# A decoder's routed linear layer by seven half-size products over pairs, with smaller edits in its sparse MLP and its local attention

**Profiler page.** How to read it: one execution, slowest core, us unless ns; L and a number is a source line. 1 busy time by engine, 2 the same in 40 slices (tenths; PEclk the granted TensorE clock), 3 DMA queues, 4 the chain that set the end, 5 groups by cost and what they waited for, 6 DMA issues and landing times. The chain is left out here.

```text
span 4633.9 us, 60126 instructions
## 1 busy us (share of the span) xinstructions
PE 4190.0 (90%) x19346; PEld 2357.5 (51%) x19346; DVE 2764.8 (60%) x6191; ACT 1842.1 (40%) x3523; POOL 498.7 (11%) x434
## 2 busy tenths in 40 slices
PE   8999997988896999698679999999999897997998
PEld 4555553666563555365345556565656443443444
DVE  4454544666665444248688687868687706886222
ACT  3343433555552111026466464646465503332000
POOL 0000000000002455410001010101101000000111
PEclk9999998999997999899889999999999998999999
DMA  3010101111113333587266869696968544443211
GB/s 133 28 41 27 41 23 45 52 56 56 53 41 112 119 152 152 207 294 243 93 212 225 275 206 305 196 305 203 300 202 290 178 166 130 152 138 122 106 68 68
DMA packets 167932, 673.39 MB, mean 145 GB/s; under 512 B 19857, under 2 KB 21778, under 8 KB 165650
## 3 DMA queue, kind: packets, MB, share of 16 engines
q1 hardware_dynamic: 167698, 670.36, 42.5%
HBM read 572.24 MB, written 72.88 MB: 139 GB/s over the span
## 5 line engine op out<-in xcount | busy, mean ns | idle before, releaser
L2266 PE MATMUL g_ps<-g_ring,g_xT 128*128 128x344 f32 x3584 | 1060.8, 458 | 72.1 <-ACT g_u L2153 19.6
L2266 PEld LDWEIGHTS g_ps<-g_ring,g_xT 128*128 128x128 f32 x3584 | 685.2, 192 | 439.4 <-issue 34.4
L2337 PE MATMUL g_ps<-g_ring,g_sT 128*128 128x512 f32 (+1 forms) x1408 | 610.7, 593 | 2.8 <-ACTq L2184 1.8
L2171 ACT ACTIVATE g_spare_act<-g_high,g_small 128x1504 bf16<-128x1504 uint16 x256 | 394.3, 1541 | 252.3 <-DVE g_small L1965 194.8
L2171 ACT ACTIVATE g_spare_act<-g_low,g_small 128x1504 bf16<-128x1504 uint16 x256 | 394.2, 1541 | 127.0 <-DVE g_small L1965 116.6
L2337 PEld LDWEIGHTS g_ps<-g_ring,g_sT 128*128 128x128 f32 (+1 forms) x1408 | 265.0, 190 | 336.3 <-issue 330.6
L1938 DVE TENSOR_SCALAR_CACHE_REDUCE g_spare<-g_low,g_small 128x1248 uint16<-128x1248 uint16 x256 | 376.8, 1509 | 15.6 <-issue 5.7
L1938 DVE TENSOR_SCALAR_CACHE_REDUCE g_spare<-g_high,g_small 128x1248 uint16<-128x1248 uint16 x256 | 376.4, 1508 | 2.5
L593 PE MATMUL a_ps<-a_wqkv,a_xT 128*128 128x512 f32 x768 | 338.1, 594 | 0.0
L1997 DVE TENSOR_TENSOR g_u<-g_u,g_ps 128x344 f32<-128x344 f32 x276 | 138.4, 510 | 218.1 <-PE g_ps L2266 196.0
L529 ACT ACTIVATE a_probs<-a_ps,a_nmax 128x128 f32<-128x128 f32 x512 | 181.3, 366 | 215.8 <-DVE a_nmax L438 207.6
(11 more groups left out here) (271 smaller groups left out, 5639.6 us busy)
## 6 DMA issues: line engine op xcount, KB each, us to landing
g_ring<-w_sums SPq DMA_DIRECT2D x256, 688.0 KB, 5.1
g_ring<-in_w_gu SPq DMA_DIRECT2D x192, 688.0 KB, 5.2
g_ring<-in_w_down SPq DMA_DIRECT2D x160, 512.0 KB, 3.7
m_blocks<-in_w_gu SPq DMA_DIRECT2D x16, 1376.0 KB, 8.4
w_sums<-m_blocks SPq DMA_DIRECT2D x32, 688.0 KB, 3.7
c_vf<-c_vf SPq DMA_DIRECT2D x64, 256.0 KB, 3.8
a_xn<-in_x SPq DMA_DIRECT2D x16, 512.0 KB, 4.0
a_xr<-in_x SPq DMA_DIRECT2D x16, 512.0 KB, 3.5
```

What stands on the lines that cost most here:

```text
L2171: nc.scalar.activation(spare_act[:, p, :], keys[:, p, DVE_COLS:I], ACT.Sign, scale=-1.0, bias=trial[:, p:p + 1], accum_out=signs[:, p:p + 1])
L2266: last = nc.tensor.matmul(PS[:, bank, 0:WIDE], xT[:, half, a, c, :], ring[:, slot, c * WIDE:(c + 1) * WIDE], start=(c == 0), stop=(c == HC ...
L2337: last = nc.tensor.matmul(PS[:, 2 * p + own, :], sT[0:q, p, c, :], ring[0:q, slot, h * BANK:(h + 1) * BANK], start=(c == 0), stop=(c == le ...
```

**Timings so far.**

| What | Value |
|---|---|
| time of the profiled execution | 4636.07 us |
| its span | 4633.9 us, granted TensorE clock 0.961 |
| TensorE (PE) busy over the span | 4190.0 us (90%) |
| VectorE (DVE), ScalarE (ACT), GpSimd (POOL) busy | 2764.8, 1842.1, 498.7 us |
| PE in the routed layer | from 4286.9 us to about 4627 us |
| PE idle ahead of the routed layer's first transpose | 18.9 us, ended by a DMA |
| base weights of the routed layer: two loads of 2048 KB | 14.8 us each to landing (median) |
| GpSimd, bias of both batches in the routed layer | 4.65 us for two operations of 128x1024 |
| PE idle at the start of local attention | 13.8 us (for GpSimd's set-up), then 5.2 us (for VectorE) |

**Reference program.**

```python
# 2: local attention: per batch, 8 heads of 16 channels, a window of 16 positions over 1024, softmax(q.k) v, output product
x = x + _L0_xattn_ref(_layernorm(x), ctx_4096, Wq, bq, Wk, bk, Wv, bv, Wo, bo)
...
# 4: sparse MLP (I = 2752)
s = silu(x @ w_gate.T)
s[the half of each row that is smallest in magnitude] = 0
y = (s * (x @ w_up.T)) @ w_down.T
...
# 6: routed linear: 8 experts of rank 16
base_out = einsum("bsd,od->bso", x, W_base) + b_base          # 1024 x 1024
weights = sparsemax(einsum("bsd,ed->bse", x, W_router) + b_router)
h = einsum("bsd,edr->bser", x, lora_A)
return base_out + einsum("bser,bse,ero->bso", h, weights, lora_B)
```

**Patch.** In the routed layer a pair is the unit: X is 256x1024 and W 1024x1024, each cut in four blocks. VectorE makes four combinations of W's blocks once; for each pair GpSimd makes four sums of X's blocks; seven products of 128x512 by 512x512 (4 instructions of the source each, 28 a pair) replace eight (32 a pair), and VectorE, ScalarE and GpSimd combine the results (u1, u2, u3) into the residual tile. The next pair is turned and its low-rank product made inside the current pair. In the sparse MLP the second pair's x is turned after two of the four steps of the first gate pass instead of after it, and the first pair's search does three counts ahead of the second pair's gate steps. In local attention the multiplication by the reciprocal sums is done in halves, the first x load and norm come ahead of the constants, and only the margins of the padded tiles are set to zero.

Local attention:

```diff
             def _(sp):
-                sp.dma_start(ident[:, :], eye).then_inc(loaded, 16)
+                open_slots(sp, x_tile + c_tile + norm.landed)
+                norm.load_one(sp, 0, 0)
                 sp.dma_start(w[:, :, :], w_x).then_inc(loaded, 16)
                 sp.dma_start(bias[:, :], b_x).then_inc(loaded, 16)
                 sp.dma_start(par[:, :], parity).then_inc(loaded, 16)
+                sp.dma_start(ident[:, :], eye).then_inc(loaded, 16)
+                sp.dma_start(mask[:, :], band).then_inc(loaded, 16)
                 sp.dma_start(vrow[:, :], v_row).then_inc(loaded, 16)
-                sp.dma_start(mask[:, :], band).then_inc(loaded, 16)
...
                 def load_ctx(it, p):
                     sp.wait_ge(c_tile[p].free, c_tile[p].turn(it))
                     sp.dma_start(cpad[:, p, LEFT:LEFT + D], rows(ctx_in, it, p)).then_inc(c_tile[p].full, 16)
 
-                norm.load_one(sp, 0, 0)
+                load_ctx(0, 0)
                 norm.load_one(sp, 0, 1)
-                sp.wait_ge(made, 2)
-                load_ctx(0, 0)
                 load_ctx(0, 1)
...
             def _(pool):
-                pool.memset(cpad[:, :, :], 0.0).then_inc(made, 1)
                 pool.memset(norm.nhalf[:, :], -0.5).then_inc(made, 1)
-                pool.memset(kpad[:, :, :], 0.0).then_inc(made, 1)
+                for padded in (cpad, kpad):
+                    pool.memset(padded[:, :, 0:LEFT], 0.0).then_inc(made, 1)
+                    pool.memset(padded[:, :, LEFT + D:PADDED], 0.0).then_inc(made, 1)
                 pool.memset(ones[:, :], 1.0).then_inc(made, 1)
                 pool.wait_ge(loaded, LOADS)
...
-                v.wait_ge(made, 10)
-                norm.vector(v, 0)
+                norm.stats_one(v, 0, 0)
+                norm.apply_one(v, 0, 0)
+                v.wait_ge(made, MADE)
...
                 def divided(b, p):
 
                     v.wait_ge(rsum_ready, b + 1)
-                    whole = o[:, p, :, :, :].rearrange("p i e q -> p (i e q)")
-                    nc.vector.tensor_tensor(whole, whole, rsum[:, p, :, :].rearrange("p i n -> p (i n)"), ALU.mult)
-                    v.drain().then_inc(o_ready, 1)
+                    for h in range(2):
+                        part = o[:, p, 8 * h:8 * (h + 1), :, :].rearrange("p i e q -> p (i e q)")
+                        nc.vector.tensor_tensor(part, part, rsum[:, p, 2 * h:2 * h + 2, :].rearrange("p i n -> p (i n)"),
+                                                ALU.mult).then_inc(o_ready, 1)
...
 
                 second_queries(0, 0, project_at("q1", None, 0, False))
+                norm.stats_one(v, 0, 1)
+                norm.apply_one(v, 0, 1)
...
                     if i == 0 and not is_first(b, 2):
-                        act.wait_ge(o_ready, b - 1)
+                        act.wait_ge(o_ready, 2 * (b - 1))
                     act.wait_ge(full[total], total_turn)
                     nc.scalar.activation(rsum[:, p, i, :], PS[:, total, :], ACT.Copy).then_inc(free[total], 1)
...
                 def outputs(b, p, where):
-                    pe.wait_ge(o_ready, b + 1)
                     for h, (bank, turn_) in enumerate(where):
+                        pe.wait_ge(o_ready, 2 * b + (h + 1))
                         pe.wait_ge(free[bank], turn_)
                         for e in range(2):
                             done = nc.tensor.matmul(PS[:, bank, :], wo[:, e, :], o[:, p, 8 * h:8 * (h + 1), e, :],
```

Sparse MLP:

```diff
 
+SECOND_TURNED = 2
+COUNTS_FIRST = 3
 COUNTS_EARLY = 28
 COUNTS_BEHIND_FIRST = 17
...
                     if first:
+                        some(COUNTS_FIRST)
                         for q in range(STEPS):
                             gate_step(1, 1, q, lambda at: some(1))
                         for q in range(STEPS):
...
-                def x_taken(j, half):
+                def x_taken(j, half, bank=4):
                     for n, to in enumerate((A11, A12, A21, A22)):
                         act.wait_ge(x_turned, 4 * j + (n + 1))
-                        nc.scalar.activation(xT[:, half, to, :, :], PS[:, 4 + n, :].rearrange("p (c t) -> p c t", c=HC),
+                        nc.scalar.activation(xT[:, half, to, :, :], PS[:, bank + n, :].rearrange("p (c t) -> p c t", c=HC),
                                              ACT.Copy).then_inc(xT_ready, 1)
...
                 for q in range(STEPS):
                     gate_p1(0, q)
                     silu(0, 0, q)
-                x_taken(1, 1)
+                    if q == SECOND_TURNED - 1:
+                        x_taken(1, 1, 0)
 
...
                     if left:
                         for q in range(STEPS):
-                            if not (first or second) and q == 0:
-                                some(1)
+                            if q == 0 and not second:
+                                some(COUNTS_FIRST if first else 1)
                             gate_p1(j + 1, q)
                             some(3)
                             silu(j + 1, 1 - half, q)
...
-                def turn_x(j, first=None):
+                def turn_x(j, bank=4, start=False):
 
                     for n in range(4):
                         p, i = n // 2, n % 2
                         if i == 0:
                             pe.wait_ge(norm.ready[p], j + 1)
-                        if not (isinstance(j, int) and j == 0):
-                            if first is None:
-                                pe.wait_ge(sT_ready, len(TURNS) * (j - 2) + (EARLY + n + 1))
-                            else:
-                                pe.wait_ge(gate_taken, NT * STEPS)
+                        if not start:
+                            pe.wait_ge(sT_ready, len(TURNS) * (j - 2) + (EARLY + n + 1))
                         for c in range(4 * i, 4 * i + 4):
-                            last = nc.tensor.transpose(PS[:, 4 + n, (c % 4) * P:(c % 4 + 1) * P],
+                            last = nc.tensor.transpose(PS[:, bank + n, (c % 4) * P:(c % 4 + 1) * P],
                                                        norm.xn[:, p, c * P:(c + 1) * P], ident[:, :])
                         last.then_inc(x_turned, 1)
...
                             bank_free(j, m - 4, gate_first, gate_taken)
+                        elif isinstance(j, int) and j == 1:
+                            bank_free(0, LOADS_W - 4 + m, gate_first, gate_taken)
                         product(half, m // NP, m % NP, gate_load(j, m), gate_full)
+                        if isinstance(j, int) and j == 0 and m == NP * SECOND_TURNED - 1:
+                            turn_x(1, 0, start=True)
 
...
                 pe.wait_ge(loaded, 16)
-                turn_x(0)
+                turn_x(0, start=True)
                 gate(0, 0)
-                turn_x(1, first=True)
 
```

Routed layer:

```diff
+
+RX11, RX12, RX21, RX22, RXS1, RXS2, RXS3, RXS4 = range(8)
+RB11, RB21, RB22, RB12, RT1, RT2, RT4 = range(7)
+RT3 = RB12
+Q1, Q6, Q7, Q5, Q2, Q4, Q3, Q22 = range(8)
+R_PRODUCTS = [(RX11, RB11), (RXS2, RT2), (RXS3, RT3), (RXS1, RT1), (RX12, RB21), (RX22, RT4), (RXS4, RB22)]
+R_BANKS = [4, 5, 6, 7, 4, 5, 6, 7]
+R_RAISED = {Q2: (0, 0), Q4: (1, 0), Q3: (0, 1), Q22: (1, 1)}
+R_TU2, R_TU3, R_TV, R_T11, R_T21, R_T12, R_T22 = range(1, 8)
+R_TAKES = 7
+R_SUMS_NEEDED = {Q6: 2, Q7: 3, Q3: 4}
+R_MADE_NEEDED = {Q6: 2, Q7: 3, Q4: 4}
+
+
+def each_step_one_ahead(engine, body):
+
+    body(0, 0, 2)
+    with engine.Fori(0, PAIRS // 2 - 2) as i:
+        body(i * 2 + 1, 1, 2)
+        body(i * 2 + 2, 0, 2)
+    body(PAIRS - 3, 1, 2)
+    body(PAIRS - 2, 0, 1)
+    body(PAIRS - 1, 1, 0)
 
...
+                residual(0, 0)
+                sp.dma_start(bb[:, :], b_base.to_broadcast([P, D])).then_inc(bb_loaded, 16)
+                sp.dma_start(wlb[:, :], w_lb).then_inc(wlb_loaded, 16)
+                norm.load(sp, 1)
+
+                def body(j, odd, left):
+                    if left == 2:
+                        norm.load(sp, j + 2)
+                    if not is_first(j):
+                        store(j - 1, 1 - odd)
+                        if left:
+                            sp.wait_ge(stored[1 - odd], ((j - 1) // 2 + 1) * 32 if isinstance(j, int)
+                                       else (j - 1 - (1 - odd)) * 16 + 32)
+                    if left:
+                        residual(j + 1, 1 - odd)
+
+                each_step_one_ahead(sp, body)
+                store(PAIRS - 1, 1)
+                for s in stored:
...
+                def x_sums(j, odd):
+                    a = [xT[:, odd, n, :, :] for n in range(8)]
+                    pool.wait_ge(xT_ready, 4 * (j + 1))
+                    nc.gpsimd.tensor_tensor(a[RXS1], a[RX21], a[RX22], ALU.add).then_inc(xs_ready, 1)
+                    pool.drain()
+                    nc.gpsimd.tensor_tensor(a[RXS2], a[RXS1], a[RX11], ALU.subtract).then_inc(xs_ready, 1)
+                    nc.gpsimd.tensor_tensor(a[RXS3], a[RX11], a[RX21], ALU.subtract).then_inc(xs_ready, 1)
```

(233 more changed lines are left out.)

129 lines of the change are left out of this document (35 added, 94 removed).

**Effect.** Faster: a run takes 1.6% less time than it did.

After the change the kernel takes 4550.59 us (median of four, 4545.31 to 4551.21), against 4616.06 us before in the same comparison (4611.54 to 4619.35): a ratio of 0.9842, 95% interval 0.9817 to 0.9867, faster by 65.5 us in the medians. The profiled execution took 4550.19 us and its span is 4548.4 us at a granted clock of 0.962. The profiled execution of before took 4636.07 us, about 20 us more than its median, so the two traces differ by 86 us. Which part of this is the change has to be sorted out first.

What follows compares the result with a forecast made beforehand. The routed layer before was taken as bound by TensorE in a chain of its own. Savings of 57 (routed layer), 11 and 4 (local attention) and 10 (sparse MLP) sum to 82 us less, 4534 us, range 4508 to 4562.

Steps and rivals of the forecast that it cites:

- The forecast of 57 us: Routed layer as a whole: 62 us less over eight pairs, less 5 us given back by the first pair.
- The routed layer's pair: Routed layer, TensorE: 28 base products for 32 and less idle time; 35 us a pair for 42.7, 62 over eight.
- the forecast's counter-case: Routed layer: the combining chain (VectorE, GpSimd, bank) holds TensorE about 12 us a pair, 96 in all, 4630 us; called unlikely.
- the forecast of 14: Routed layer, GpSimd: eight added half-size operations beside its bias work, about 14 us in each 35, so not the limit.
- How the idle time went: Routed layer: copies fall beside base products, so most of the roughly 2 us of idle time a batch goes.
- The routed layer's start: First pair's second product waits for weight blocks and combinations, second pair's x is queued behind all weights; 5 us charged.
- Local attention: TensorE's 14 waits, 23.7 us in all, are for the multiplication now halved; about 1 us a batch goes, 11 us less.
- The start: Local attention's start: x loaded and normed ahead of the constants gives 4 us.
- the 15 us forecast for this layer: Local attention: 11 us from the halved multiplication and 4 us from the start.
- The sparse MLP: Three counts fill VectorE's wait of up to 16.2 us, gate products start a few us sooner; 10 us less.

**Why the prediction was right in sum, and where its steps missed.**

The prediction was 82 us less, 4534 us; measured were 65.5 us less in the medians, and 73 us by the ratio of 0.9842 (61 to 84). The main cause of the gain is the routed layer. With that layer alone changed the kernel took 58 us less (ratio 0.9874), and its stage went from 358.8 to between 300.3 and 301.5 us in three traces. The forecast of 57 us for it came out, but by misses that cancel: the pairs gave 65 us instead of 62, the gap ahead of the layer 3 us that were not forecast, and the start took back 11 us instead of 5.

**The routed layer's pair: right in cause, near in size.** The forecast was 35 us a pair for 42.7, from twice the longer of two unequal batches. A pair really took 42.27 us, and it is 34.0 to 34.3 now: 8.2 us less instead of 7.7. Putting an eighth product of the same size back into every pair cost 26 us (327.6 against 301.5 us of the stage), so 26 of the 58 us are the one product in eight. With that eighth product the stage was still 31 us shorter than before (358.8 to 327.6), mostly by idle time of TensorE that is gone. In the old layer TensorE stood still 3.76 us a pair: 0.77 us in every batch for the copy of x, 0.22 ahead of the turning of h, 0.42 for the copy of h, and between batches 0.70 and 0.24 us by turns. The new pair has 0.50 us of idle time, 3.3 us less, which is 26 us over eight pairs. The other engines did not become the limit, and no row of the pair shows TensorE waiting for a bank, where the forecast's counter-case had put 12 us a pair. GpSimd works 16 of 34 us; the forecast of 14 left out its 1.4 us for the norm.

**How the idle time went: half right.** The prediction gave it to the copies falling beside base products. For h that stands in the trace: its copy lies behind a base product. For x it hardly matters. With the next pair's transposes and low-rank product after the last product of the current pair, the stage was only 3.8 us longer. Taking two batches at once already leaves one stop for the copies of x where there were two, and the turning of h stands between products in either order. The pauses for h and between batches are gone in both orders. Which of them goes by the drains (points where the program lets an engine finish) and which by the order was not tried.

**The routed layer's start: mis-sized.** I charged 5 us. TensorE's part of the stage is 285.7 us (4254.2 to 4539.9), and eight pairs at 34.1 are 272.8, so the start costs 12.9 us. Before, that part was 340.0 us and eight pairs were 338.2, so 1.8 us were there already, and the change took back 11 us. The first gates wait on VectorE behind the combinations of W, and then run beside GpSimd's first bias. In the trace of after:

```profile
4254.24 4.01 PE L3019 MATMUL r_ps<-r_ident,r_xn 128*128 128x128 f32 x16 [15.70 <-DVE r_xn L95]
4259.03 6.12 PE L3030 MATMUL r_ps<-r_wa,r_xT 128*128 128x136 f32 x32 [0.78 <-ACT r_xT L2987]
...
4267.00 3.35 DVE L2951 TENSOR_TENSOR r_wb<-r_wb 128x2048 f32<-128x2048 f32 x1
...
4271.06 4.64 POOL L2873 TENSOR_TENSOR r_xr<-r_xr,r_bb 128x1024 f32<-128x1024 f32 x2 [2.86 <-DMA r_bb<-in_b_base]
4271.13 4.99 DVE L2913 TENSOR_TENSOR r_runs<-r_runs 128x8 f32<-128x8 f32 x6
...
4277.61 0.69 PE L3037 MATMUL r_ps<-r_ident,r_h 128*128 128x128 f32 x2 [5.59 <-DVE r_h L2927]
```

Six operations of 8 columns, 0.88 us in a later pair (4328.74), take 4.99 us here, and TensorE waits 5.6 us for h. The rest is mainly the first pair's transposes and low-rank product, at a granted clock of 0.57 in the first 11 us (4254 to 4265; 6.12 us for a low-rank product that takes 3.87 later), and a wait of 1.2 us for the second pair's norm.

The gap ahead of the layer, which the prediction left out, is 3.2 us shorter. Before, TensorE's first transpose waited for all constants, the last of them the router's bias:

```profile
4286.95 1.97 PE L183 MATMUL r_ps<-r_ident,r_xn 128*128 128x128 f32 x8 [18.90 <-DMA r_br<-in_b_router]
```

Now it waits for the identity and the first norm alone, 15.70 us. The wait was 15.7 to 15.9 us in all five traces with the new layer, and 18.9 to 20.3 us in the three with the old.

**Local attention: the step that failed.** The prediction read the 14 waits of up to 1.72 us ahead of TensorE's output products as waits for the multiplication by the reciprocal sums, and expected 11 us from doing it in halves. With the multiplication made whole again the 14 waits were 1.7 us each against 1.5 with the halves, and the kernel took no longer (ratio 0.9841 against 0.9842, a comparison that leaves 18 us to either side, so the waits decide). The waits were for the products' bank, freed by a copy that VectorE starts 2.0 us after the multiplication has ended. The halves give 3.7 us in these waits and in the last one. The start gives another 3 us (idle time of 13.8 and 5.2 us before, 15.1 and 1.0 after), not 4. With local attention alone changed the kernel took 2 us less by the ratio (0.9995, between 8 less and 3 more), so the 15 us forecast for this layer lie outside the interval. The rows themselves held the warning: the waits name the copy (L866), not the multiplication (L874).

**The sparse MLP: right in size, and its two causes were not told apart.** Forecast were 10 us from filling the 16.2 us in which VectorE waited with three counts of the search, and from starting the second pair sooner. The wait for the first pair's search fell from 52.7 to 41.2 us, the stage from 1889.5 to 1878.6 us. VectorE makes the three counts in 11.4 us where it used to wait, about what the search gains. But the counts and the earlier transposes were changed together. With this stage alone changed the kernel took 12 to 27 us less.

The stages thus give 57, 7 and 11 us, 75 in all, against 73 by the ratio and 65.5 by the medians. The 86 us between the two traces have 8.6 us in a layer that the change doesn't touch and some 6 us in local attention that its edits don't explain. The times don't hold them: with local attention alone changed the trace had both, and the kernel took only 2 us less. Whether the new local attention makes the short form of that untouched layer (477 us, against 485 to 489) more frequent stays open. The four traces with the multiplication in halves have it and the four with it whole do not, but the measured times show no gain of that size.

**What to carry to other kernels.**

A stage in which TensorE stops after every transpose, copy and drain can win as much by a new order (here two batches as one unit, without stops for the copies) as by dropping one product in eight: here 31 and 26 us. Count both before choosing, by the idle time in a period and by the period's products. Before halving an operation that a wait seems to end, read which instruction the row names and follow the queue between the two: an operation that stands ahead of the releaser in the same engine's queue is paid in full, in halves or whole. Take the length of a period from the start of one to the start of the next of the same kind, as two halves of it need not be equal. And before reading a difference of two traces as the change's, compare the stages that it doesn't touch.

**What the runs showed of the hardware.**

GpSimd and VectorE hold each other up, and a shift of 2 us decides how much. The layer behind local attention is the same code in all kernels. It was 485 to 489 us long in the three traces with the old local attention ahead of it. With the new one it was about 477 us in four traces, and 485.6 us in the one with the multiplication whole. Its start in the trace of before, VectorE and GpSimd:

```profile
1483.30 4.50 POOL L1355 TENSOR_TENSOR m_wb<-m_wb 128x2048 f32<-128x2048 f32 x1 [1.89 <-DMA m_wb<-in_w_b]
...
1483.71 4.17 DVE L1406 SCALAR_TENSOR_TENSOR m_gate<-m_sc,m_e 128x64 f32<-128x64 f32 x1
...
1487.94 4.50 POOL L1357 TENSOR_TENSOR m_wb<-m_wb 128x2048 f32<-128x2048 f32 x1
...
1488.40 8.54 DVE L1413 TENSOR_SCALAR m_gate<-m_gate,m_gsum 128x64 f32<-128x64 f32 x2
1492.39 4.50 POOL L1358 TENSOR_TENSOR m_wb<-m_wb 128x2048 f32<-128x2048 f32 x1
```

and in the trace of after:

```profile
1470.77 0.23 DVE L1411 SCALAR_TENSOR_TENSOR m_gate<-m_sc,m_e 128x64 f32<-128x64 f32 x1
...
1471.53 0.42 DVE L1418 TENSOR_SCALAR m_gate<-m_gate,m_gsum 128x64 f32<-128x64 f32 x2
1472.16 4.52 POOL L1360 TENSOR_TENSOR m_wb<-m_wb 128x2048 f32<-128x2048 f32 x1 [3.69 <-DMA m_wb<-in_w_b]
```

The VectorE operations are 64 columns wide and take 0.2 us alone. Where GpSimd's large operation started ahead of them they end with it: 1487.88 with 1487.80, and 1496.94 with 1496.89. In after VectorE was through 0.2 us before GpSimd began, and the 12 us never arose. In before TensorE waits 10.4 us for the result, in after no such wait is listed. The Trainium skill, "SBUF — State Buffer", section "SBUF: two separate sides", calls the port pair that the two share an "exclusive lock": a GpSimd operation and a VectorE operation that reads two operands from SBUF or runs in a two-port mode do not get it together, and whichever starts first keeps it for its whole instruction. The trace agrees, with the ends 0.05 and 0.08 us apart.

After the idle 15.7 us ahead of the routed layer TensorE was granted 0.57 of its clock on average in its first 11 us, so mostly the lower of its levels of 1.2 and 2.4 GHz, and its low-rank products for a pair took 6.12 us there against 3.87 us in a later pair. A change that moves more work into a stage's first us pays for this.
